# A three-stage decoder layer on eight cores: means and normalisations move from GpSimd and ScalarE to VectorE, and a sixth piece of the factors is summed there

## The chip, the cores and the metric

The kernel runs on all eight cores of one Trainium2 chip. Cores 0 to 3 are on one die, cores 4 to 7 on the other. Each core has five engines: TensorE (PE) multiplies matrices, VectorE (DVE), ScalarE (ACT) and GpSimd (POOL) compute element by element, and SyncE (SP) issues DMAs. GpSimd can issue DMAs too. Each engine takes its own instructions strictly in the order of the program, and waits at semaphores for the others. The metric is the device time of the slowest core, in microseconds (us).

## What is computed

Two cores share one of four batches; each gives 512 of its 1024 rows (tokens), four tiles of 128 rows. Nothing is exchanged between cores: the first half of the batch is computed on both where a later row needs it.

```python
x = x + mixer(layernorm(x))             # h = a*h + b over the tokens, a, b = tanh(x W + b), then h Wout
x = x + xattn(layernorm(x), ctx)        # energies of ctx (1024 x 1024), softmax, x @ attention^T
x = x + ffn(layernorm(x), factors)      # x @ sum of 8 factors (1024 x 1024 each) / sqrt(8) + bias
```

There are three layer normalisations: xn1 of the input, xn2 after the mixer and xn3 after the attention. Each needs the mean of a row and the power -0.5 of its variance.

## The kernel before

**Stages.** `projections` makes queries and keys of the context. `turn_xn1(0..7)` transposes the eight normalised tiles of the input (tiles 0 to 3 are the first half of the batch, 4 to 7 the core's own, kept in `rows`). `gates(0)` and `gates(1)` compute the tanh arguments, `scan` runs the recurrence, `energies(0..7)`, `exponentials`, `divide` and `turn_probs` make the transposed attention, and `mixer(0..3)` gives the first result, which `first_result` adds to `rows`. Then xn2 is normalised, transposed (`turn_xn2`) and split into a high and a low half of 16 bits (`high_xn2` on ScalarE, `low_xn2` on VectorE). `attend(t, h, ...)` multiplies tile t by half h of the attention, in 24 products of 128x512 each, cut in quarters of six. The same follows for xn3 and `ffn(t, h, ...)`.

**Order.** Every engine has a list of calls written out one by one; the list alone sets its order. `BANKS` says which results take turns in each of the eight PSUM banks: a result waits until the one ahead of it in its bank has been read (`banks_free`).

**The factors.** They are summed in eight pieces (two halves h of four parts a), seven additions each. A piece in `BY_DMA` is summed by DMAs that GpSimd issues and that add while they write (`add_factors`); each waits for the one before it on its piece. The others are loaded by SyncE into a place given by `STAGE_OF` and added by VectorE (`add_staged`). When the four pieces of a half are complete, `factors_max` (ScalarE) takes their largest value, `largest_spread`, `spread_largest` and `scale` make a scale of it, and `high_factors` and `low_factors` split the half.

**The statistics.** For xn1, VectorE takes mean and variance (`xn1_statistics`), GpSimd the power and a shift (`deviation(0..7)`), and ScalarE normalises (`normalise_x`). For xn2 and xn3, GpSimd divides the sum of the row (`mean`), ScalarE squares (`square`), GpSimd scales the sum of squares, takes the power and makes a shift (`deviation(8..15)`), and ScalarE normalises (`normalise_x1`, `normalise_x2`). GpSimd also adds the bias of the last stage to `rows` (`add_bias`, one tile of 128x1024 each).

## Time and profile before

| | |
|---|---|
| median of two runs | 203.54 us (203.53 to 203.56) |
| the profiled execution | 204.18 us |
| its span on the slowest core (core 5) | 202.6 us |
| spans, cores 0 to 3 | 195.8 to 196.4 us |
| spans, cores 4 to 7 | 198.3 to 202.6 us |
| TensorE busy, core 5 | 185.7 us, 92% |
| VectorE, ScalarE, GpSimd busy | 121.7, 101.4 and 53.2 us |

The span goes from the first to the last instruction of a core. What the run takes beyond it lies around the program. A busy share is an average over stages that have different limits, and a TensorE that is busy may still run at a lower clock: the granted clock, 1.00 for 2.4 GHz, stands beside it in the views by stretch. The profile's matmul rows overlap by some tenths of a microsecond, since ends are modelled; the distance between two starts tells more than a length.

### The profile page before, as it was taken

How to read it: one execution, taken by the hardware profiler on the slowest of the kernel's cores; microseconds unless marked ns; L12 is line 12 of the kernel's file. 1: busy time of each engine (PE TensorE's matmuls, PEld its weight loads, DVE VectorE, ACT ScalarE, POOL GpSimd, SP SyncE). 2: the span in 40 equal slices, each digit the busy share in tenths (PEclk: the TensorE clock that was granted, in tenths of full speed). 3: DMA queues.
4: the chain of work that ended last, by engine and by line, in shares of the span. 5: the costliest groups of instructions: out<-in, count | busy, mean ns of one | idle time of the engine just before them, and what ended most of it. 6: DMA issues, size and time to landing. Idle time of an engine off the chain costs nothing.

```text
span 202.6 us, 2632 instructions; the slowest of 8 cores (195.8 to 202.6 us)
## 1 busy us (share of the span) xinstructions
PE 185.7 (92%) x733; PEld 94.4 (47%) x733; DVE 121.7 (60%) x174; ACT 101.4 (50%) x122; POOL 53.2 (26%) x84
## 2 busy tenths in 40 slices
PE   7993799958999988999999969999999999999994
PEld 7441574515456534545634443544445454444472
DVE  1006668448977999995972724779997387410120
ACT  0005779999569999799700264329202928000000
POOL 1001425601311328482130263004004980000000
PEclk9999579999988888888888877888888888888887
DMA  5989999999999999999999999999800111101111
GB/s 96 267 264 359 279 382 340 298 268 279 274 273 279 275 272 282 312 309 271 271 277 276 341 335 270 272 319 333 209 13 3 52 52 52 52 3 52 52 52 52
DMA packets 13965, 44.14 MB, mean 218 GB/s; under 512 B 1680, under 2 KB 2448, under 8 KB 13952
## 3 DMA queue, kind: packets, MB, share of 16 engines
q1 hardware_dynamic: 10928, 32.97, 48.4%
q0 software_dynamic: 3024, 11.01, 27.3%
q8 instruction: 6, 0.10, 0.2%
q14 instruction: 7, 0.06, 0.1%
HBM read 41.88 MB, written 2.10 MB: 217 GB/s over the span
## 4 chain that ended last, share of the span: by engine, by line
PE 47%; DMA 28%; DVE 7%; issue 7%; ACT 4%; SPq 3%; POOL 2%; DVEq 0%; ACTq 0%; POOLq 0%
PE ps L702 37%; DMA qT<-f_in 13%; DMA stage<-f_in 10%; PE ps L696 6%; DMA front<-x_in 4%; PE ps L712 3%; DVE f_sum L606 2%; SPq L242 2%; PE ps L751 2%; ACT front L356 1%; DVE pt_lo L550 1%; DVE rows L568 1%; POOL rstd L306 1%; SPq L241 1%; DVE stats L515 1%
## 5 line engine op out<-in xcount | busy, mean ns | idle before, releaser
L702 PE MATMUL ps<-pt_hi,turned_b 128*128 128x512 f16 x128 | 47.3, 441 | 0.6 <-DVE pt_lo L550 0.5
L328 POOL DMA_DIRECT2D f_sum<-f_in x21 | 19.1, 971 | 37.8 <-DMA f_sum<-f_in 37.2
L702 PE MATMUL ps<-pt_lo,turned_b 128*128 128x512 f16 x64 | 28.2, 441 | 0.0
L702 PE MATMUL ps<-f_first,turned_a 128*128 128x512 f16 x96 | 26.6, 436 | 0.0
L702 PE MATMUL ps<-f_sum,turned_a 128*128 128x512 f16 (+1 forms) x120 | 25.4, 384 | 0.0
L702 PEld LDWEIGHTS ps<-pt_hi,turned_b 128*128 128x128 f16 x128 | 14.1, 110 | 20.3 <-issue 20.2
L606 DVE TENSOR_TENSOR f_sum<-f_sum,stage 128x1024 f32<-128x1024 f32 x18 | 22.0, 1224 | 2.4 <-DMA stage<-f_in 2.2
L384 ACT ACTIVATE front<-rows,minus_mean 128x1024 f32<-128x1024 f32 x8 | 9.1, 1143 | 25.1 <-POOL minus_mean L295 25.1
L696 PE MATMUL ps<-ident,front 128*128 128x128 f32 x96 | 15.6, 323 | 6.5 <-ACT front L356 6.2
L696 PEld LDWEIGHTS ps<-ident,front 128*128 128x128 f32 x96 | 13.7, 167 | 12.1 <-issue 11.8
L702 PEld LDWEIGHTS ps<-f_sum,turned_a 128*128 128x128 f16 x120 | 13.1, 109 | 12.4 <-issue 11.4
L306 POOL TENSOR_TENSOR rstd<-spread,minus_half 128x1 f32<-128x1 f32 x16 | 11.0, 690 | 26.6 <-DVE spread L522 25.4
L662 DVE SCALAR_TENSOR_TENSOR rows<-ps,w_s,rows 128x512 f32<-128x512 f32 x7 | 5.2, 749 | 20.6 <-PE ps L702 18.7
L732 PE MATMUL ps<-kT,qT 128*128 128x512 f32 x32 | 16.6, 656 | 0.6 <-ACT kT L350 0.6
L702 PEld LDWEIGHTS ps<-f_first,turned_a 128*128 128x128 f16 x96 | 10.4, 109 | 14.0 <-issue 13.8
L712 PE MATMUL ps<-turned_b,wqkT 128*128 128x512 f32 x32 | 16.6, 672 | 0.4 <-DMA turned_b<-ctx_in 0.4
L751 PE MATMUL ps<-turned_a,wabT 128*128 128x512 f32 x32 | 16.1, 634 | 0.0
L515 DVE BATCH_NORM_STATS2 stats<-front 128x6 f32<-128x512 f32 x8 | 5.1, 685 | 14.8 <-DMA front<-x_in 14.8
L356 ACT ACTIVATE front<-rows,shift,rstd 128x1024 f32<-128x1024 f32 x8 | 9.9, 1235 | 4.4 <-POOL shift L314 4.4
L606 DVE TENSOR_TENSOR f_sum<-f_sum,front 128x1024 f32<-128x1024 f32 x8 | 9.8, 1222 | 2.6 <-DMA front<-f_in 2.0
L540 DVE TENSOR_REDUCE neg_max<-ps 128x1 f32<-128x1024 f32 x8 | 9.6, 1214 | 2.8 <-PE ps L732 2.8
L702 PEld LDWEIGHTS ps<-pt_lo,turned_b 128*128 128x128 f16 x64 | 7.0, 110 | 8.9 <-issue 8.7
(88 smaller groups left out, 251.4 us busy)
## 6 DMA issues: line engine op xcount, KB each, us to landing
f_sum<-f_in POOLq DMA_DIRECT2D x21, 512.0 KB, 10.9
stage<-f_in SPq DMA_DIRECT2D x18, 512.0 KB, 23.0
f_sum<-f_in SPq DMA_DIRECT2D x8, 512.0 KB, 22.3
front<-f_in SPq DMA_DIRECT2D x8, 512.0 KB, 24.8
turned_b<-ctx_in SPq DMA_DIRECT2D x8, 256.0 KB, 6.6
front<-x_in SPq DMA_DIRECT2D x4, 512.0 KB, 10.0
rows<-x_in SPq DMA_DIRECT2D x4, 512.0 KB, 15.0
out<-rows SPq DMA_DIRECT2D x7, 256.0 KB, 2.1
```

What stands on the lines that cost most here:

```text
L306: gp.tensor_tensor(rstd[:, n:n + 1], spread[:, n:n + 1], minus_half[:, :], ALU.pow).then_inc(ln_rstd, 1)
L328: gp.dma_start(f_piece(h, a), f_in[h, a, r], accum_op=ALU.add).then_inc(f_added[h, a], 16)
L356: return nc.scalar.activation(dst, src, ACT.Identity, bias=shift[:, n:n + 1], scale=rstd[:, n:n + 1])
L384: nc.scalar.activation(front[:, t % 2, :], rows[:, t, :], ACT.Square, bias=minus_mean[:, n:n + 1], accum_out=squares[:, n:n + 1]).then_inc ...
L515: V.bn_stats(stats[:, n, 6 * h:6 * h + 6], src[:, h * HALF:(h + 1) * HALF]).then_inc(ln_parts, 1)
L540: V.tensor_reduce(neg_max[:, m:m + 1], pair(f"E{m}")[:, :], AX.X, ALU.max, negate=True)\
L606: V.tensor_tensor(f_piece(h, a), f_piece(h, a), staged(n), ALU.add)\
L696: last = nc.tensor.transpose(pair(event)[:, k * P:(k + 1) * P], src[:, k * P:(k + 1) * P], ident[:, :])
L702: done = mm(ps, stationary(a), moving(b), start=first and n == 0, stop=last and n == 2)
L712: last = mm(pair(f"Q{h}")[:, i * HALF:(i + 1) * HALF], wqkT[:, k, i, :], ctxT[:, h, k, :], start=k == 0, stop=k == KC - 1)
L732: last = mm(pair(f"E{m}")[:, h * HALF:(h + 1) * HALF], qT[:, m * P:(m + 1) * P], kT[:, h * HALF:(h + 1) * HALF], start=True, stop=True)
L751: done = mm(bank(f"G{g}"), wabT[:, k, :], xn1T[:, k, :], start=k == 0, stop=k == KD - 1)
```

## The change

`mean` and all of xn2's and xn3's normalisations move to VectorE, and so do xn1's for the tiles 0 to 3 (`normalise_front`). ScalarE keeps xn1's tiles 4 to 7, and now also scales the sum of squares behind each `square`, in an instruction of 128x1. GpSimd keeps the power, xn1's shifts for tiles 4 to 7, the bias and the DMAs. Two pieces of the factors are summed by DMA in place of three: 14 additions instead of 21, and 42 on VectorE instead of 35. The lists of all engines and the table of banks are new.

```diff
-BY_DMA = [(0, 3), (1, 2), (1, 3)]
+BY_DMA = [(0, 3), (1, 3)]
...
             def deviation(n):
...
-                    gp.wait_ge(squares_ready, n - XT + 1)
-                    gp.tensor_scalar(spread[:, n:n + 1], squares[:, n - XT:n - XT + 1], XN_SCALE ** -2 / D,
-                                     EPS * XN_SCALE ** -2, ALU.mult, ALU.add).then_inc(square_spread, 1)
                     gp.wait_ge(square_spread, n - XT + 1)
...
-                else:
-                    gp.tensor_scalar(shift[:, n:n + 1], minus_mean[:, n - XT:n - XT + 1], rstd[:, n:n + 1], None,
-                                     ALU.mult).then_inc(ln_shift, 1)
...
-            deviation(7), add_factors(10), mean(0), mean(1), add_factors(1), deviation(8), mean(2), mean(3)
...
+            add_factors(2), deviation(7), add_factors(8), deviation(8), deviation(9), add_factors(1), deviation(10)
+            add_factors(1), deviation(11), add_factors(2), deviation(12), deviation(13), deviation(14), deviation(15)
+            add_bias(0), add_bias(1), add_bias(2), add_bias(3)
...
+                act.wait_ge(squares_ready, n + 1)
+                nc.scalar.activation(spread[:, XT + n:XT + n + 1], squares[:, n:n + 1], ACT.Identity,
+                                     bias=small[:, :], scale=XN_SCALE ** -2 / D).then_inc(square_spread, 1)
...
-            def normalise_x1(t):
-
-                act.wait_ge(xn1_turned, FRONT)
-                if t >= 2:
-                    act.wait_ge(xn2_turned, t - 1)
-                normalise(XT + t, front[:, t % 2, :], rows[:, t, :]).then_inc(xn2_ready, 1)
...
+            def normalise_front(n):
+                dve.wait_ge(ln_rstd, n + 1)
+                V.tensor_scalar(front[:, n, :], front[:, n, :], moments[:, n, 0:1], rstd[:, n:n + 1], ALU.subtract,
+                                ALU.mult).then_inc(front_ready, 1)
...
+            def normalised(n):
+
+                dve.wait_ge(ln_rstd, XT + n + 1)
+                dve.wait_ge(squares_ready, n + 1)
+                return V.tensor_scalar(front[:, n % 2, :], rows[:, n % OWN, :], minus_mean[:, n:n + 1],
+                                       rstd[:, XT + n:XT + n + 1], ALU.add, ALU.mult)
...
+            xn1_statistics(0), xn1_statistics(1), xn1_statistics(2), normalise_front(0), xn1_statistics(3)
...
+            projections(1, 1), projections(1, 2), projections(1, 3), turn_xn1(0), turn_xn1(1), energies(0)
```

The order moves in many places. TensorE before, between the mixer's last product and the first product of the attention (L696 is a transpose, of `probs` or of `front`, which holds xn2; L732 energies; L702 a product of `attend`):

```order
L696 MATMUL ps<-ident,probs 128x128 [waits probs_ready,x1_ready]
L696 MATMUL ps<-ident,probs 128x128 x7
L732 MATMUL ps<-kT,qT 128x512 [waits x1_ready]
L732 MATMUL ps<-kT,qT 128x512
L696 MATMUL ps<-ident,front 128x128 [waits xn2_ready,pt_ready]
L696 MATMUL ps<-ident,front 128x128 x7
L732 MATMUL ps<-kT,qT 128x512 [waits pt_ready]
L732 MATMUL ps<-kT,qT 128x512
L696 MATMUL ps<-ident,front 128x128 [waits xn2_ready,pt_ready]
L696 MATMUL ps<-ident,front 128x128 x7
L702 MATMUL ps<-pt_hi,turned_b 128x512 [waits xn2T_ready,pt_ready]
```

Energies stand ahead of each of the two transposes of xn2. TensorE now, from `turn_probs(3)` to the first products of the mixer (L768, L769):

```order
L696 MATMUL ps<-ident,probs 128x128 [waits probs_ready,exp_done,gates_ready]
L696 MATMUL ps<-ident,probs 128x128 x7
L732 MATMUL ps<-kT,qT 128x512 [waits pt_ready]
L732 MATMUL ps<-kT,qT 128x512
L732 MATMUL ps<-kT,qT 128x512 [waits exp_done]
L732 MATMUL ps<-kT,qT 128x512
L768 MATMUL ps<-wqkT,mix_hs 128x512 [waits exp_done,mix_consts,mix_w_lo,hs_hi,hs_lo]
L769 MATMUL ps<-wqkT,mix_hs 128x512
```

Both energies, of blocks 6 and 7, have moved ahead of the mixer. Behind the mixer TensorE now has, up to the first product of the attention:

```order
L696 MATMUL ps<-ident,probs 128x128 [waits probs_ready,x1_ready]
L696 MATMUL ps<-ident,probs 128x128 x7
L696 MATMUL ps<-ident,probs 128x128 [waits probs_ready,x1_ready]
L696 MATMUL ps<-ident,probs 128x128 x7
L696 MATMUL ps<-ident,front 128x128 [waits xn2_ready,exp_done]
L696 MATMUL ps<-ident,front 128x128 x7
L696 MATMUL ps<-ident,front 128x128 [waits xn2_ready,pt_ready]
L696 MATMUL ps<-ident,front 128x128 x7
L702 MATMUL ps<-pt_hi,turned_b 128x512 [waits xn2T_ready,pt_ready]
```

Four transposes follow each other with nothing between them. VectorE before, from the four `first_result` (L568) to the first remainder of xn2 (L573); L606 is an addition of factors, L550 a remainder of the probabilities:

```order
L568 SCALAR_TENSOR_TENSOR rows,row_total<-ps,w_s,rows 128x1024 [waits mixer_done,residual_ready]
L545 RECIPROCAL row_inv<-row_sum 128x1 [waits exp_done]
L568 SCALAR_TENSOR_TENSOR rows,row_total<-ps,w_s,rows 128x1024 [waits mixer_done,residual_ready]
L606 TENSOR_TENSOR f_sum<-f_sum,stage 128x1024 [waits stage_loaded9,stage_added]
L568 SCALAR_TENSOR_TENSOR rows,row_total<-ps,w_s,rows 128x1024 [waits mixer_done,residual_ready] x2
L606 TENSOR_TENSOR f_sum<-f_sum,stage 128x1024 [waits stage_loaded10,stage_added]
L550 SCALAR_TENSOR_TENSOR pt_lo<-ps,pt_hi 128x8x128 [waits pt_hi_ready] x3
L606 TENSOR_TENSOR f_sum<-f_sum,front 128x1024 [waits stage_loaded5,stage_added]
L573 TENSOR_TENSOR turned_b<-ps,turned_b 128x1024 [waits xn2_hi]
```

An addition, three remainders of the probabilities and another addition stood between the last first result and xn2's remainder. VectorE now (L564 `first_result`, L514 `mean`, L525 normalisation, L602 addition of factors, L546 remainder of the probabilities, L569 the first remainder of xn2):

```order
L564 SCALAR_TENSOR_TENSOR rows,row_total<-ps,w_s,rows 128x1024 [waits mixer_done,residual_ready] x2
L514 TENSOR_SCALAR minus_mean<-row_total 128x1 [waits x1_ready] x2
L564 SCALAR_TENSOR_TENSOR rows,row_total<-ps,w_s,rows 128x1024 [waits mixer_done,residual_ready] x2
L514 TENSOR_SCALAR minus_mean<-row_total 128x1 [waits x1_ready]
L525 TENSOR_SCALAR front<-rows,minus_mean,rstd 128x1024 [waits ln_rstd,squares_ready]
L514 TENSOR_SCALAR minus_mean<-row_total 128x1 [waits x1_ready]
L602 TENSOR_TENSOR f_sum<-f_sum,stage 128x1024 [waits stage_loaded10,stage_added]
L525 TENSOR_SCALAR front<-rows,minus_mean,rstd 128x1024 [waits ln_rstd,squares_ready]
L602 TENSOR_TENSOR f_sum<-f_sum,front 128x1024 [waits stage_loaded5,stage_added]
L546 SCALAR_TENSOR_TENSOR pt_lo<-ps,pt_hi 128x8x128 [waits pt_hi_ready] x2
L541 RECIPROCAL row_inv<-row_sum 128x1 [waits exp_done]
L569 TENSOR_TENSOR turned_b<-ps,turned_b 128x1024 [waits xn2_hi]
```

Between the first results and the first remainder of xn2 there are now also three means and two normalisations, with two additions and two remainders of the probabilities.

## Rows read from the trace of the kernel before

**Rows 1.** page, part 1: busy us and share of the span by engine

```profile
...
PE 185.7 (92%) x733; PEld 94.4 (47%) x733; DVE 121.7 (60%) x174; ACT 101.4 (50%) x122; POOL 53.2 (26%) x84
```

**Rows 2.** every core: span and mean granted clock

```profile
...
core 0: 196.4 us, clock 0.834
...
core 5: 202.6 us, clock 0.840
...
core 7: 198.3 us, clock 0.854
```

**Rows 3.** core 0, stretches: PE PEld DVE ACT POOL, then clock, DMA share, GB/s

```profile
...
175.00:203.00 28.00, 18.26 (x109) 10.39 (x107) 3.22 (x5) 0.00 (x0) 0.00 (x0) 0.98 0.10 38
```

**Rows 4.** core 5, the same columns

```profile
...
35.00:54.00 19.00, 15.84 (x54) 8.02 (x55) 12.75 (x20) 17.50 (x20) 5.42 (x8) 1.00 1.03 282
54.00:175.00 121.00, 116.88 (x469) 56.86 (x468) 91.33 (x115) 68.96 (x89) 40.51 (x52) 0.81 0.81 228
```

**Rows 5.** core 5, TensorE in order of time: start us, length us, [idle before]

```profile
...
21.60 1.94 PE L696 MATMUL ps<-ident,front 128*128 128x128 f32 x8 [4.45 <-ACT front L356]
23.33 3.62 PE L712 MATMUL ps<-turned_b,wqkT 128*128 128x512 f32 x4
...
46.36 2.21 PE L696 MATMUL ps<-ident,f_first 128*128 128x128 f32 x16 [2.51 <-ACT gate_b L433]
...
57.44 1.23 PE L696 MATMUL ps<-ident,probs 128*128 128x128 f32 x8
58.49 2.27 PE L751 MATMUL ps<-turned_a,wabT 128*128 128x512 f32 x4
...
70.05 0.43 PE L765 MATMUL ps<-wqkT,mix_hs 128*128 128x512 f16 x1
...
85.53 0.42 PE L702 MATMUL ps<-pt_hi,turned_b 128*128 128x512 f16 x1
...
119.69 1.86 PE L696 MATMUL ps<-ident,front 128*128 128x128 f32 x8 [1.74 <-ACT front L356]
```

**Rows 6.** core 7, TensorE, the first product of the attention

```profile
...
85.56 0.42 PE L702 MATMUL ps<-pt_hi,turned_b 128*128 128x512 f16 x1
```

**Rows 7.** core 5, VectorE in order of time

```profile
...
16.89 1.29 DVE L515 BATCH_NORM_STATS2 stats<-front 128x6 f32<-128x512 f32 x2 [14.77 <-DMA front<-x_in]
...
18.70 1.29 DVE L515 BATCH_NORM_STATS2 stats<-front 128x6 f32<-128x512 f32 x2
...
26.92 1.29 DVE L515 BATCH_NORM_STATS2 stats<-rows 128x6 f32<-128x512 f32 x2 [2.75 <-DMA rows<-x_in]
...
132.21 0.29 DVE L621 TENSOR_SCALAR w_spread<-ones,w_most 128x128 f32<-128x128 f32 x1
...
162.94 1.36 DVE L621 TENSOR_SCALAR w_spread<-ones,w_most 128x128 f32<-128x128 f32 x1
```

**Rows 8.** VectorE by form: count | busy us, mean ns | idle before

```profile
...
L606 DVE TENSOR_TENSOR f_sum<-f_sum,stage 128x1024 f32<-128x1024 f32 x18 | 22.0, 1224 | 2.4 <-DMA stage<-f_in 2.2
...
L515 DVE BATCH_NORM_STATS2 stats<-front 128x6 f32<-128x512 f32 x8 | 5.1, 685 | 14.8 <-DMA front<-x_in 14.8
...
L568 DVE SCALAR_TENSOR_TENSOR rows<-ps,w_s,rows 128x1024 f32<-128x1024 f32 x4 | 5.0, 1270 | 0.0
```

**Rows 9.** core 5, ScalarE in order of time

```profile
...
30.22 1.24 ACT L356 ACTIVATE f_first<-rows,shift,rstd 128x1024 f32<-128x1024 f32 x1
...
51.09 1.17 ACT L411 ACTIVATE probs<-probs,row_inv 128x1024 f32<-128x1024 f32 x1
...
75.42 1.14 ACT L384 ACTIVATE front<-rows,minus_mean 128x1024 f32<-128x1024 f32 x1
```

**Rows 10.** core 5, GpSimd in order of time

```profile
...
80.00 0.57 POOL L306 TENSOR_TENSOR rstd<-spread,minus_half 128x1 f32<-128x1 f32 x1
...
159.55 6.97 POOL L334 TENSOR_TENSOR rows<-rows,fbias_all 128x1024 f32<-128x1024 f32 x3
```

**Rows 11.** page, part 6: DMAs issued by GpSimd, KB each, us to landing

```profile
...
f_sum<-f_in POOLq DMA_DIRECT2D x21, 512.0 KB, 10.9
```

166 lines of the change are left out of this document (81 added, 85 removed).

## The prediction

> **What bounds the kernel now.** I read the page's first part, then the spans of the cores, the granted clock by stretch, and TensorE in order of time. TensorE is busy 185.7 of 202.6 us [rows 1], and from the first product of the attention (85.53 us on core 5) it works almost without a break to the end [rows 5]: eight halves of the attention, eight of the last stage and some transposes. The change adds or removes no matrix product. So a gain must come from TensorE's waits, and there are two kinds. Ahead of the attention core 5 waits 4.45 us for the first normalised tile, then 2.51 us behind the gates [rows 5], and some more, all because VectorE, GpSimd and ScalarE form chains. Behind 85.53 us only core 5 has a wait worth the name, 1.74 us at 119.69. Core 7 starts the attention at 85.56 [rows 6] and ends its span at 198.3 [rows 2], so the stretch from there, without such waits, takes 112.7 us. Core 5 takes 202.6 - 85.53 = 117.1.
>
> The clock is the second thing to see. Core 5 is granted 1.00 up to 54 us and 0.81 after it [rows 4]; core 0 has fallen earlier but is at 0.98 in the last stretch [rows 3] and ends at 196.4 [rows 2]. Cores 4 to 7 set the time. Besides, a wait costs more than itself: behind the idle 4.45 us eight transposes take 1.94 us and four rows of projections 3.62, where full-clock transposes take 2.21 for sixteen, and behind the 1.74 us they take 1.86 instead of 1.23 [rows 5]. That is the lower of TensorE's two levels, 1.2 GHz. Of core 5's 4.4 us over core 7, some 2.5 are waits (with two of 0.3 to 0.5), and 1.9 is what the low level took.
>
> **The front.** The statistics of a tile take VectorE 18.70 - 16.89 = 1.81 us [rows 7]. The first normalisation now stands behind three of them: 16.89 + 5.4 = 22.3, where ScalarE started before at about 20. Its price isn't in the trace for 1024 elements. Below: 0.69, what 512 elements cost [rows 8]. Above: w_spread, the same kind of instruction on 128 elements, takes 0.29 [rows 7], which is one element per cycle and makes 1.2 for 1024, as the additions' 1.22 [rows 8]. I take 0.7, because w_spread took 1.36 once, and then ended where one of three bias additions of GpSimd (6.97 / 3 = 2.3 each, from 159.55) [rows 10] ended. So it goes another way than its neighbours, which did not wait, and its price at 128 elements need not carry to 1024; 1.2 stays the upper end. The Trainium skill (VectorE: DVE Perf Modes, The perf-mode tier table) has tensor_scalar in fp32 at twice tensor_tensor's rate, through two ports; by it the estimate would be (512 + 151) / 0.96 = 0.69 us, by the small row 1.2.
>
> The first transpose then starts at 23.4 instead of 21.6, the second at 25.8, and the third and fourth normalisation stand behind the statistics of tile 4, which wait for their DMA until 26.92 [rows 7]. In return all projections are finished by 17.2 + 3.4 = 20.6 and two energies (3.4 us) fit in between. With the low level again for some 3 us, turn_xn1(2) ends at 33. What then follows is ScalarE: six copies, three normalisations, four residuals, three steps of the mixer's weights, two tanh, two exponentials and the first division. Nearly this list ran before from 30.22 to 52.25 [rows 9], 22.0 us, without a pause, and it is no shorter now: the normalisations of tiles 0 to 3 that ScalarE loses stood mostly ahead of it. From 33 it ends at 55, and turn_probs(0) starts at 55.2. Before it started at 57.44 with one quarter of the gates (2.1 us to the next start, 2.27 long) more behind it [rows 5]. So the two orders are level here: 55.2 + 2.1 = 57.3. The freed ScalarE time and the filled TensorE wait are worth nothing at this point.
>
> From 55.2 TensorE has four transposes at 1.05, three quarters of gates and four energies at 2.1 each: 18.9 us, and mixer(0) starts at 74.1. It started at 70.05 before [rows 5], with 4.2 us of energies (blocks 6 and 7) still to do behind it. Level again, but here the order of work matters.
>
> **From the mixer to the attention.** Mixer(0) takes 1.05: 75.1. VectorE is still in an addition to 76.0. Two first results of 1.27 [rows 8]: 78.5. The means, now behind them: 78.8 at ScalarE. A square with its accumulator takes 1.13 [rows 9], the new instruction of 128x1 behind it between 0.19 and 0.6; I take 0.3 with its wait: 80.3. The power 0.57 [rows 10] and two hops: 81.0. VectorE is in the third and fourth first result until 81.5. Normalisation: 82.2. Transpose to 83.6. ScalarE meanwhile has the second square, an exponential, two copies, the third square (five at 1.1 and two small ones) and only then high_xn2(0): 86.3 to 87.3. VectorE has from 82.2 a mean, an addition, a normalisation, an addition and two remainders of the probabilities, 1.2 or 0.7 each: 87.9. Then low_xn2(0), 1.15: 89.05, and the first product of the attention at **89.3** instead of 85.5. The energies that used to fill this latency are gone from it, so TensorE is idle for about 6 us of the 15, in one piece of about 3.5 at the end. With the normalisation at 1.2 it is 90.3, and with fewer hops and a shorter front 87.
>
> Off the path: GpSimd loses eight means, eight scalings, twelve shifts. Its queue still holds deviation(8) behind the tenth accumulating DMA, the fifth of its piece. At 10.9 us each [rows 11] from 35 it is issued at 35 + 43.6 + 1.8 = 80.4 or, with two in flight in place of three, earlier; wanted is 80.3. Cost 0 to 1.
>
> **Behind the attention's start.** Seven more additions at 1.22, eight normalisations at 0.7 and eight means are about 15 us more on VectorE, beside TensorE's work, which hides them as long as each result comes in time. The tightest place: from the end of attend(2,1) VectorE has eleven additions (13.6 with their waits), three normalisations (2.1 to 3.6), two remainders of xn3, two updates of rows and three means, 20.7 to 22.3 us in all, before ffn(1,0) may start; TensorE gets there in two halves, three transposes and one half more, 22.1. So it fits, with 1.4 us to spare or 0.2 too little. I take 0. The loads come in time: seven transfers by accumulating DMA less, and the additions are later than before.
>
> **Sum.** 89.3 + 112.7 [rows 2, 6] = 202.0; the low clock level once behind the idle piece, 1.9 as on core 5: 203.9 as span, against 202.6. The profiled execution has 1.6 around its span, so 205.5 against 204.18; the median of the runs is 0.64 below that execution: **204.8**.
>
> **Rivals.** *VectorE becomes the bound (slower).* The place is the end of the attention. deviation(15) is directly followed by the bias additions on GpSimd, and normalise_x2(3) and the last three additions of factors fall beside them. If these wait as w_spread did [rows 7, 10], each loses up to 2.3 us; of the 7 us some 4 are spare: 3 remain. With a normalisation of 1.2, the start at 90.3 and 0.2 to 1 at ffn(1,0), it is 204.8 + 1.0 + 0.6 + 3 = 209.4. It decides from the point at which VectorE's list above exceeds 22.1 us. For it speaks the row of 1.36, against it that no two-input addition beside GpSimd's large ones is in the trace. The Trainium skill (SBUF — State Buffer, Who interferes with whom) has GpSimd locked out, or locking out, for a whole instruction both against two-port modes and against two SBUF inputs; by that rule the rival is certain in kind, and its 3 us depend on the margins only; the trace agrees as far as w_spread's 1.36 goes.
>
> *The front pays off (faster).* If VectorE's and ScalarE's chains run as much shorter as ScalarE's 12 lost normalisations suggest, the waits of 4.45 and 2.51 shrink by half and the low level goes, and the attention starts at 82 to 84: 83 + 112.7 + 0.9 = 196.6. Against it stands the list of 22 us on ScalarE.
>
> *The clock.* If cores 4 to 7 were granted in the last 26 us what core 0 is [rows 3], they would gain 0.19 of that: 204.8 - 4.9 = 199.9. Nothing in the change asks for it.
>
> *The change does not relieve GpSimd.* The queue holds deviation(8) as worked out above: 205.8.
>
> **How the numbers follow.** My forecast, the start of the attention 2 to 5 us later and a time of 201 to 207.6, has 0.60; GpSimd's queue 0.05 within it. VectorE as the bound 0.22, nearly all of it above 207.6. The front 0.10 and the clock 0.08, of which 0.13 is below 199.5. A measurement of this kernel can tell about 2% from no change, here 199.5 and 207.6. Low end: a start at 87 without the low level, 87 + 112.7 + 0.9 = 200.6, a little lower for the clock: 200. High end: the rival's 209.4, so 209.5. Faster 0.13, same 0.65, slower 0.22.
>
> **What would show it.** The first product of the attention at 89 on core 5 (87 to 91). TensorE idle about 6 us between mixer(0) and it, where it was under 3. A normalisation of 0.7 us. turn_probs(0) near 55. Eight halves at the same pace at 0.81. Wrong would be: an attention that starts before 86, a wait of more than 1 us at ffn(1,0) or at spread_largest(2), or the last additions stretched to over 2 us beside the bias.

## The result, and the profile after

| | before | after |
|---|---|---|
| median | 202.65 us (10 runs, 202.12 to 203.56) | 207.22 us (12 runs, 206.79 to 208.11) |
| profiled execution | 204.18 us | 206.79 us |
| first product of the attention, mean of the eight cores | 86.4 us | 90.0 us |
| mixer(0), mean of the eight cores | 70.9 us | 75.0 us |

The changed kernel is slower: ratio 1.022, 95% interval 1.019 to 1.025, so the loss is clear of zero, and whether it is above 2% is not settled. The times of experiments below stand beside the kernel before on their own chip (202.84, 202.46, 203.01 and 202.64 us in the four groups). In those groups many cores of an execution were granted a clock of 0.95 on average and others 0.83 to 0.85; the time is set by the latter, and single rows are compared at like clock, while means are over all eight cores.

First the page, part 1 (busy time and share by engine):

```profile
...
PE 185.7 (90%) x733; PEld 95.2 (46%) x733; DVE 144.1 (70%) x202; ACT 91.1 (44%) x118; POOL 42.8 (21%) x49
```

TensorE does the same work as in [rows 1]; VectorE has gone from 121.7 to 144.1 us, ScalarE from 101.4 to 91.1 and GpSimd from 53.2 to 42.8. Spans of four cores, to hold against [rows 2]:

```profile
...
core 0: 204.9 us, clock 0.842
...
core 4: 205.2 us, clock 0.843
core 5: 205.3 us, clock 0.834
```

Cores 0 and 1 are no longer granted the high level in the last stretch, as core 0 was before [rows 3], and end at 205; cores 6 and 7 now are (from 175 to 200 us 0.81 on core 0, 1.00 on cores 6 and 7). The kernel before is held against core 4 as well as core 5 below. Its span and its first product of the attention before:

```profile
...
core 4: 201.8 us, clock 0.847
...
87.95 0.42 PE L702 MATMUL ps<-pt_hi,turned_b 128*128 128x512 f16 x1
```

From that product to the end, core 4 took 201.8 - 87.95 = 113.85 before and 205.2 - 90.41 = 114.8 now, core 5 115.1. TensorE of core 5 in order of time (start, length, idle before), which answers to [rows 5]:

```profile
...
22.99 1.06 PE L696 MATMUL ps<-ident,front 128*128 128x128 f32 x8 [2.51 <-DVE front L506]
...
56.37 1.12 PE L696 MATMUL ps<-ident,probs 128*128 128x128 f32 x8
...
75.18 0.44 PE L768 MATMUL ps<-wqkT,mix_hs 128*128 128x512 f16 x1
...
78.66 0.42 PE L768 MATMUL ps<-wqkT,mix_hs 128*128 128x512 f16 x1 [1.21 <-DVE rows L564]
...
81.59 2.45 PE L696 MATMUL ps<-ident,probs 128*128 128x128 f32 x16 [0.60 <-DVE rows L564]
84.39 1.25 PE L696 MATMUL ps<-ident,front 128*128 128x128 f32 x8 [0.35 <-ACT probs L373]
87.78 1.25 PE L696 MATMUL ps<-ident,front 128*128 128x128 f32 x8 [2.13 <-DVE pt_lo L546]
90.20 0.58 PE L702 MATMUL ps<-pt_hi,turned_b 128*128 128x512 f16 x1 [1.18 <-DVE turned_b L569]
...
170.21 1.74 PE L702 MATMUL ps<-f_first,turned_a 128*128 128x512 f16 x6 [0.78 <-DVE turned_a L582]
```

There are four waits between mixer(0) and the attention and one at its start: 1.21, 0.60, 0.35, 2.13 and 1.18, 5.5 us in 15.0, where core 5 before had 0.40 and 1.00. Behind it there is a single wait, 0.78 us at ffn(3,0), in 115 us. How full the engines are in those stretches, core 5 (from and to, length, then busy us of PE, PEld, DVE, ACT, POOL, then clock, DMA share, GB/s), before:

```profile
...
70.05:85.53 15.48, 13.85 (x58) 7.09 (x57) 15.36 (x20) 13.54 (x18) 8.02 (x15) 0.81 1.05 289
...
118.00:125.00 7.00, 5.31 (x20) 3.07 (x21) 2.23 (x2) 5.68 (x7) 4.09 (x7) 0.66 1.02 301
```

and after:

```profile
...
56.37:75.18 18.81, 18.81 (x61) 10.02 (x60) 14.16 (x17) 16.48 (x23) 3.47 (x5) 0.82 1.05 299
75.18:90.20 15.02, 9.55 (x49) 5.48 (x48) 14.72 (x23) 10.35 (x17) 4.61 (x6) 0.81 1.04 284
...
90.00:100.00 10.00, 9.79 (x45) 6.01 (x46) 9.58 (x10) 8.28 (x13) 4.13 (x3) 0.71 1.03 271
```

Between mixer(0) and the attention VectorE was busy 15.36 of 15.48 us already before. A mean share of 60% [rows 1] hid that. The low level of the clock shows in two places: before, behind core 5's wait of 1.74 us [rows 5] (0.66 from 118 to 125 us, where cores 4, 6 and 7 had 0.81), and after, behind the idle piece ahead of the attention (0.71; 0.66 to 0.76 on the eight cores). ScalarE, and VectorE's first result, in the changed kernel:

```profile
...
72.57 1.10 ACT L373 ACTIVATE probs<-ps,neg_max 128x1024 f32<-128x1024 f32 x1
...
79.75 1.15 ACT L362 ACTIVATE front<-rows,minus_mean 128x1024 f32<-128x1024 f32 x1 [3.63 <-DVE minus_mean L514]
...
87.40 1.00 ACT L423 ACTIVATE turned_b<-ps 128x1024 f16<-128x1024 f32 x1
...
77.04 1.28 DVE L564 SCALAR_TENSOR_TENSOR rows<-ps,w_s,rows 128x1024 f32<-128x1024 f32 x1
```

The first row is exponentials(5), the second square(0), the third high_xn2(0), with no idle time between the last two: from 79.75 to 88.40, 8.65 us of ScalarE's list. The remainder on VectorE and the attention stand directly behind it. The fourth row is first_result(0), which VectorE takes up when an addition of factors has ended.

At the other end VectorE meets the bias additions of GpSimd. VectorE, core 5:

```profile
...
155.44 2.84 DVE L525 TENSOR_SCALAR front<-rows,minus_mean,rstd 128x1024 f32<-128x1024 f32 x1
158.20 3.37 DVE L602 TENSOR_TENSOR f_sum<-f_sum,stage 128x1024 f32<-128x1024 f32 x1
161.50 1.21 DVE L582 TENSOR_TENSOR turned_a<-ps,turned_a 128x1024 f16<-128x1024 f32 x1
162.63 2.23 DVE L602 TENSOR_TENSOR f_sum<-f_sum,stage 128x1024 f32<-128x1024 f32 x1
164.79 0.74 DVE L658 SCALAR_TENSOR_TENSOR rows<-ps,w_s,rows 128x512 f32<-128x512 f32 x1
165.45 2.71 DVE L602 TENSOR_TENSOR f_sum<-f_sum,front 128x1024 f32<-128x1024 f32 x1
```

and GpSimd's four additions, from 154.79 to 167.08:

```profile
...
154.79 12.29 POOL L315 TENSOR_TENSOR rows<-rows,fbias_all 128x1024 f32<-128x1024 f32 x4 [0.27 <-POOL rstd L291]
```

The normalisation (L525), 0.81 us elsewhere, takes 2.84, and the additions of factors (L602), 1.22 elsewhere, take 1.69 each, 2.23 and 2.71. The remainder from PSUM (L582) at 161.50 and the result (L658) keep their 1.21 and 0.74 in the midst of them. Lost by VectorE: 2.03 + 0.93 + 1.01 + 1.49 = 5.5 us. GpSimd's four take 3.1 us each, where three took 2.3 each beside less of VectorE's work [rows 10].

### The profile page after: what moved, and what is told of

Its sections match the earlier page's. It is cut to its first block, busy times and chain, and to the rows that moved or that the text cites. A ratio compares the mean times of both kernels' runs of the same rounds, so it can differ in the third digit from the quotient of the medians.

```text
span 205.3 us, 2642 instructions; the slowest of 8 cores (200.3 to 205.3 us)
## 1 busy us (share of the span) xinstructions
PE 185.7 (90%) x733; PEld 95.2 (46%) x733; DVE 144.1 (70%) x202; ACT 91.1 (44%) x118; POOL 42.8 (21%) x49
## 4 chain that ended last, share of the span: by engine, by line
PE 51%; DVE 17%; issue 12%; DMA 7%; SPq 5%; ACT 4%; POOL 2%; DVEq 1%; ACTq 0%; POOLq 0%
PE ps L702 37%; DMA rows<-x_in 7%; DVE f_sum L602 7%; PE ps L696 6%; PE ps L754 4%; PE ps L732 3%; DVE stats L481 2%; SPq L242 2%; DVE neg_max L536 2%; SPq L246 1%; POOL rstd L291 1%; DVE pt_lo L546 1%; ACT turned_a L391 1%; DVE rows L564 1%; SPq L241 1%
## 5 line engine op out<-in xcount | busy, mean ns | idle before, releaser
L702 PE MATMUL ps<-pt_hi,turned_b 128*128 128x512 f16 x128 | 46.8, 442 | 1.2 <-DVE turned_b L569 1.2
L291 POOL TENSOR_TENSOR rstd<-spread,minus_half 128x1 f32<-128x1 f32 x16 | 14.9, 930 | 86.9 <-ACT spread L365 57.2
L702 PE MATMUL ps<-pt_lo,turned_b 128*128 128x512 f16 x64 | 28.3, 442 | 0.0
L602 DVE TENSOR_TENSOR f_sum<-f_sum,stage 128x1024 f32<-128x1024 f32 x20 | 27.6, 1379 | 0.5
L702 PE MATMUL ps<-f_first,turned_a 128*128 128x512 f16 x96 | 26.0, 436 | 0.8 <-DVE turned_a L582 0.8
L702 PE MATMUL ps<-f_sum,turned_a 128*128 128x512 f16 (+1 forms) x120 | 25.4, 384 | 0.0
L702 PEld LDWEIGHTS ps<-pt_hi,turned_b 128*128 128x128 f16 x128 | 14.0, 110 | 20.4 <-issue 20.3
L443 ACT ACTIVATE woutT<-f_sum 128x1024 f32<-128x1024 f32 x8 | 8.4, 1055 | 29.5 <-DVE f_sum L602 29.3
L696 PE MATMUL ps<-ident,front 128*128 128x128 f32 x96 | 14.8, 308 | 6.3 <-DVE front L506 3.8
L309 POOL DMA_DIRECT2D f_sum<-f_in x14 | 13.0, 948 | 35.4 <-DMA f_sum<-f_in 34.1
L702 PEld LDWEIGHTS ps<-f_sum,turned_a 128*128 128x128 f16 x120 | 13.0, 109 | 12.4 <-issue 11.4
L732 PE MATMUL ps<-kT,qT 128*128 128x512 f32 x32 | 17.9, 710 | 0.0
L696 PEld LDWEIGHTS ps<-ident,front 128*128 128x128 f32 x96 | 12.8, 158 | 9.9 <-issue 9.3
L702 PEld LDWEIGHTS ps<-f_first,turned_a 128*128 128x128 f16 x96 | 10.3, 108 | 15.1 <-issue 15.0
L712 PE MATMUL ps<-turned_b,wqkT 128*128 128x512 f32 x32 | 14.2, 597 | 1.1 <-DMA turned_b<-ctx_in 1.1
L658 DVE SCALAR_TENSOR_TENSOR rows<-ps,w_s,rows 128x512 f32<-128x512 f32 x7 | 5.2, 745 | 13.9 <-PE ps L702 13.9
L602 DVE TENSOR_TENSOR f_sum<-f_sum,front 128x1024 f32<-128x1024 f32 x9 | 12.5, 1385 | 0.2
L315 POOL TENSOR_TENSOR rows<-rows,fbias_all 128x1024 f32<-128x1024 f32 x4 | 12.3, 3101 | 0.3 <-POOL rstd L291 0.3
```

The costliest lines, as they stand in the source:

```text
L291: gp.tensor_tensor(rstd[:, n:n + 1], spread[:, n:n + 1], minus_half[:, :], ALU.pow).then_inc(ln_rstd, 1)
L309: gp.dma_start(f_piece(h, a), f_in[h, a, r], accum_op=ALU.add).then_inc(f_added[h, a], 16)
L315: gp.tensor_tensor(rows[:, t, :], rows[:, t, :], fbias_all[:, :], ALU.add).then_inc(bias_added, 1)
L602: V.tensor_tensor(f_piece(h, a), f_piece(h, a), staged(n), ALU.add)\
L696: last = nc.tensor.transpose(pair(event)[:, k * P:(k + 1) * P], src[:, k * P:(k + 1) * P], ident[:, :])
L702: done = mm(ps, stationary(a), moving(b), start=first and n == 0, stop=last and n == 2)
```

## Experiments

The changed kernel was run again, as the base of one group.

> The changed kernel once more, unaltered, beside the three others of this group on the same chip: 206.8 to 208.1 as measured at first, 4 to 5 us over the kernel before. It is the base for the three others.

Measured 205.53 us (6 runs, 205.10 to 207.76) against 203.01: +2.5, where the first group had +4.6. Its cores at the low clock show the same starts (89.8 on core 2) and the same five waits. They end earlier, 113.7 us behind that start on core 2 in place of 115.1: they were granted 0.89 in place of 0.81 from 180 us on.

**The parts alone, in the old order.** First the engines: the lists, banks and transfers of the kernel before, with the moved means and normalisations (excerpts).

```diff
-high_probs(4), square(1), normalise_x1(0), high_probs(5), normalise_x1(1)
+high_probs(4), square(1), high_probs(5)                      (ScalarE)
+... first_result(1), mean(0), mean(1), add_staged(1), first_result(2), first_result(3), mean(2), mean(3)
+    add_staged(1), normalise_x1(0), low_probs(3), ...        (VectorE)
```

> The kernel before with its own order of TensorE, its banks, its three pieces by DMA and its 35 additions; only the means, the normalisations of xn2 and xn3 and those of xn1's tiles 0 to 3 are on VectorE, and the scaling of the squares on ScalarE, as in the changed kernel. Theory O (the loss lies in the order, with both last energies ahead of the mixer): VectorE and ScalarE only trade work, mixer(0) and the first product of the attention start within 1 us of where they did before (70 to 72.5 and 85.5 to 88), time 201 to 204 where the kernel before has 202.7. Theory V (the work moved to VectorE lengthens its chain from the first results to xn2 by itself): two normalisations, four means and the front's four are 6 to 7 us more on VectorE ahead of the attention, which starts at 89 or later, and the time is 205.5 or more.

Measured 207.28 us (5 runs, 206.97 to 208.23) against 202.84: Theory V. Mixer(0) starts at 70.9 in the mean, as before, the attention at 89.0. TensorE of core 6, then how full the engines are between mixer(0) and the attention:

```profile
...
84.08 1.25 PE L699 MATMUL ps<-ident,front 128*128 128x128 f32 x8 [1.36 <-DVE pt_lo L548]
...
162.78 1.74 PE L705 MATMUL ps<-f_first,turned_a 128*128 128x512 f16 x6 [1.69 <-DVE turned_a L584]
```

```profile
...
71.46:89.43 17.97, 13.88 (x58) 7.07 (x57) 17.49 (x26) 12.88 (x20) 4.74 (x6) 0.81 1.04 296
```

VectorE is busy 17.49 of 17.97 us there, 2.1 more than before, and the attention comes 2.5 later. The second row of TensorE, 1.69 us at ffn(1,0), is another wait for VectorE. The two make 4.2 of the 4.4 us.

Then the sixth piece alone:

```diff
-BY_DMA = [(0, 3), (1, 2), (1, 3)]
+BY_DMA = [(0, 3), (1, 3)]
-attended(3, 0), add_staged(7), attended(3, 1), add_staged(1), low_xn3(2)
+attended(3, 0), add_staged(9), attended(3, 1), add_staged(2), low_xn3(2)
```

> The kernel before with the sixth piece of the factors on VectorE alone: 42 additions in place of 35, the seven new ones all behind the start of the attention, 14 accumulating DMAs in place of 21. Theory O: VectorE has room there, and the time stays within 1 us of the kernel before (202.7), the start of the attention unmoved. Theory V: 8.6 us more on VectorE make a wait at ffn(1,0) or at the scale of the second half, 1 to 4 us, 204 to 206.5.

Measured 207.38 us (5 runs; four at 207.04 to 208.15, one at 197.99 in which no core was held at the low clock): Theory V. The attention starts where it did (86.1), and TensorE of core 5 shows the place:

```profile
...
161.96 2.61 PE L702 MATMUL ps<-f_first,turned_a 128*128 128x512 f16 x6 [3.84 <-DVE turned_a L586]
```

A wait of 3.84 us at ffn(1,0). Both together in the old order:

> The moved engines and the sixth piece of the factors together, in the order, the banks and the stages of the kernel before (the seven new additions where the run with the sixth piece alone had them, and with its table of places). If the two costs add (4.4 us by the engines, 4.5 by the sixth piece, each alone over the kernel before): 211 to 212.5, and the new order of the changed kernel is worth about 4.5 us, since it ends at 207.2. If both costs are the same wait seen twice: 207 to 208.5, and the new order is worth nothing.

Measured 214.32 us (4 runs, 213.82 to 214.57) against 203.01, more than the sum: 11.3 where 4.4 + 4.5 were counted. Core 3:

```profile
...
168.42 1.86 PE L704 MATMUL ps<-f_first,turned_a 128*128 128x512 f16 x4 [5.85 <-DVE turned_a L583]
```

The attention starts at 89.6 in the mean and the wait at ffn(1,0) is 5.85, 1.69 + 3.84 and a little. So the two parts cost 11 us in the old order, with the additions placed as in the run before, and the new order gives 9 of them back (205.53 on the same chip). Theory O had put the loss into the new order; it does not come from there.

**Undoing the parts in the new order.** The sixth piece back to GpSimd's DMAs:

```diff
-BY_DMA = [(0, 3), (1, 3)]
+BY_DMA = [(0, 3), (1, 2), (1, 3)]
-add_staged(1), mean(7), add_staged(1), low_xn3(1), add_staged(1), normalise_x2(3), add_staged(1), low_xn3(2), ...
+mean(7), low_xn3(1), normalise_x2(3), low_xn3(2), ...
```

> The changed kernel with the sixth piece given back to the DMAs of GpSimd: 35 additions on VectorE, the seven last ones left out, 21 accumulating DMAs; all other orders as changed. If the sixth piece costs what its wait shows: the wait of 0.78 at the last stage is gone, the start of the attention stays at 90, time 206 to 206.4. If seven accumulating DMAs more hold GpSimd's powers or slow the loads: 207 or more. If VectorE's load set the time: 204 or below.

Measured 210.43 us (4 runs, 207.60 to 210.98) against 202.46: the second reading, at a place I had not named. TensorE, then VectorE, core 5:

```profile
...
124.12 0.45 PE L795 MATMUL ps<-ident,w_spread 128*128 128x128 f32 x1 [10.73 <-DVE w_spread L617]
```

```profile
...
122.29 1.23 DVE L602 TENSOR_TENSOR f_sum<-f_sum,stage 128x1024 f32<-128x1024 f32 x1 [6.26 <-DMA stage<-f_in]
```

The scale of the first half waits 10.73 us, because VectorE waits for loads (6.26 here, with others between). Core 5 had a mean clock of 0.91; on core 2, at 0.83, the wait is 2.86, and there it is another that comes last. VectorE waits for ScalarE's largest value, and ScalarE for the piece that is summed by DMA:

```profile
...
122.03 1.06 ACT L443 ACTIVATE woutT<-f_sum 128x1024 f32<-128x1024 f32 x1 [3.90 <-DMA f_sum<-f_in]
```

With three pieces taking turns, the seventh addition of piece (0, 3) is issued 19th in place of 13th. So at least two things hold the first half back, which the new order wants early: the late piece, and the loads. That the seven more accumulating DMAs slow those loads is inferred. And the run does not price the sixth piece by itself. The means and the normalisations of xn2 and xn3, and the scaling of the squares, back (xn1's tiles 0 to 3 stay on VectorE; ScalarE's list):

```diff
-divide(5), square(0), square(1), exponentials(6), high_probs(4), high_probs(5), square(2), high_xn2(0)
+divide(5), square(0), square(1), normalise_x1(0), high_probs(4), exponentials(6), normalise_x1(1), high_probs(5), high_xn2(0)
```

> The changed kernel (its order, its banks, its sixth piece, xn1's first four tiles on VectorE) with the means of xn2 and xn3 and the scaling of squares back on GpSimd and the normalisations of xn2 and xn3 back on ScalarE: 8 normalisations and 8 means, 7.7 us, less on VectorE. Theory V2: VectorE has 2.2 us less between mixer(0) and the attention and 4.4 less behind it, so the attention starts 1.5 to 2 us earlier (88 to 88.5) and the wait at ffn(3,0) is gone: 204.5 to 205.5. If ScalarE, which gets them back, is as full there: the start stays at 90 and the time at 206.5 to 207.5.

Measured 210.95 us (6 runs, 208.59 to 213.65) against 203.01; the attention at 92.0 in the mean. TensorE, core 5:

```profile
...
87.34 3.52 PE L730 MATMUL ps<-ident,front 128*128 128x128 f32 x16 [3.39 <-ACT probs L406]
...
96.89 1.65 PE L730 MATMUL ps<-ident,probs 128*128 128x128 f32 x8 [3.06 <-ACT probs L411]
```

Its two longest waits are for ScalarE, for exponentials and for a division. So ScalarE has no room for them in this list, though it is busy 44% on average. In the new order neither part can be taken back by itself.

**The energies.** Their return behind the mixer:

```diff
-turn_probs(3), energies(6), energies(7), mixer(0), mixer(1), ..., turn_xn2(0), turn_xn2(1), attend(0, 0, 0, 0)
+turn_probs(3), energies(6), mixer(0), mixer(1), ..., turn_xn2(0), energies(7), turn_xn2(1), attend(0, 0, 0, 0)
```

> The changed kernel with one call moved on TensorE: the energies of block 7 stand between the two first transposes of xn2 again, not ahead of the mixer. Theory O: mixer(0) starts 2.1 us earlier, the energies lie in the waits of 2.13 and 1.18 us ahead of the attention, which starts at about 88.3 in place of 90.2; time 205.2 to 205.8 where the changed kernel has 207.2. Theory V (VectorE and ScalarE set the start of the attention by themselves, whatever TensorE does): the start stays at 90 and so does the time, within 0.6 us.

Measured 206.30 us (4 runs; three at 205.49 to 207.30, one at 196.67 without a core at the low clock); attention at 89.0 in the mean, 0.5 earlier than in the repeated changed kernel (89.5), most of whose cores had a like clock. Nearer to V. TensorE, core 5, an execution at the high clock:

```profile
...
72.28 0.38 PE L768 MATMUL ps<-wqkT,mix_hs 128*128 128x512 f16 x1 [2.12 <-ACT probs L373]
...
89.03 0.38 PE L702 MATMUL ps<-pt_hi,turned_b 128*128 128x512 f16 x1 [1.36 <-DVE turned_b L569]
...
163.46 1.46 PE L702 MATMUL ps<-f_first,turned_a 128*128 128x512 f16 x6 [1.90 <-DVE turned_a L582]
```

The first row is mixer(0). It now waits 2.12 us for ScalarE: M0 follows E5 in its bank, and exponentials(5) has to read it first. Then both energies (excerpts; on ScalarE high_xn2(0) also stands ahead of square(2)):

```diff
+turn_probs(3), mixer(0), mixer(1), energies(6), mixer(2), ..., turn_xn2(0), energies(7), turn_xn2(1)   (TensorE)
+mean(3), low_probs(4), normalise_x1(1), low_probs(5), inverse(6), low_xn2(0), energy_max(7), add_staged(2)   (VectorE)
```

> The changed kernel with the energies of block 6 between the second and third product of the mixer and those of block 7 between the first transposes of xn2; on VectorE the largest value of block 6 stands behind two first results, and the remainders of the probabilities and of xn2 stand ahead of the additions of factors; on ScalarE xn2's first copy stands ahead of the third square. Theory O: mixer(0) at 71, attention at 85.5 to 87, time 202.5 to 204.5, so most of the 4.6 us are given back. Theory V: the start stays above 88.5 and the time above 205.5.

Measured 207.81 us (4 runs, 200.32 to 209.09); attention at 91.4. Theory V again, with a wait of 3.44 at the same place:

```profile
...
75.21 0.42 PE L768 MATMUL ps<-wqkT,mix_hs 128*128 128x512 f16 x1 [3.44 <-ACT probs L373]
```

**The bank of the mixer.**

```diff
-"... P2 E5 M0 M2 P4 ...", "... P3 M1 M3 P5 ...", "... E4 E7 Y2 ...", "... P1 E6 Y0 ..."
+"... P2 E5 M2 P4 ...", "... P3 M3 P5 ...", "... E4 M1 E7 Y2 ...", "... P1 M0 E6 Y0 ..."
```

Besides the banks, TensorE has the energies where the run before had them, and on VectorE two additions stand later: one behind low_states, one from ahead of the first results to behind mean(3).

> The changed kernel with the mixer's first two results in other banks: M0 behind P1 and M1 behind E4, so that mixer(0) no longer waits until the exponentials of block 5 have read their bank; both last energies stand behind the first products of the mixer, as in the run before, and on VectorE low_states stands ahead of an addition. The additions of factors around the first transposes of xn2 stay where they were. Theory B (the bank of E5 holds the mixer back, and ScalarE reaches exponentials(5) only at 73 to 75): mixer(0) at 72.5 in place of 75.2, the energies hidden, the attention 2 to 2.5 us earlier than in the changed kernel, at 87.5 to 88.5; time 204.7 to 205.5. Theory C (what follows the mixer on VectorE sets the start whatever the mixer does): the mixer starts earlier but the attention not before 89.3, and the time is 206.5 or more.

Measured 206.99 us (8 runs, 205.18 to 208.16) against 202.46: Theory C. TensorE, core 2:

```profile
...
72.13 0.42 PE L768 MATMUL ps<-wqkT,mix_hs 128*128 128x512 f16 x1 [1.41 <-DVE mix_hs L645]
...
75.89 3.13 PE L732 MATMUL ps<-kT,qT 128*128 128x512 f32 x4 [1.50 <-DVE rows L564]
```

Mixer(0) starts at 72.13, 3 us earlier than in the changed kernel at like clock, and the attention at 92.26, 2 us later: the energies wait 1.50 for M0 in their turn, their 4.2 us now lie between the two, and one addition more stands between the first results and the attention.

Now three additions behind the first remainder of xn2, and high_xn2(0) ahead of square(2):

```diff
-mean(3), add_staged(2), normalise_x1(1), add_staged(1), low_probs(4), low_probs(5), inverse(6), low_xn2(0)
+mean(3), normalise_x1(1), low_probs(4), low_probs(5), inverse(6), low_xn2(0), energy_max(7), add_staged(2)
```

> The run before this one, with three additions of factors moved behind the first remainder of xn2 on VectorE, and xn2's first copy ahead of the third square on ScalarE. Theory B and C together (both the bank and VectorE's list hold): the attention at 86 to 87 and a time of 203.5 to 204.5; if the bank alone held, no more than 0.5 us better than the run before this one; if VectorE alone held, the same start with the mixer at 72.5 as with it at 75.

Measured 206.73 us (4 runs, 199.98 to 207.35). The attention starts at 87.5 in the mean. At the low clock (cores 4 and 5) it starts at 88.7 and 89.6, against 89.8 and 89.9 in the repeated changed kernel, and nothing of it arrives at the end: from there core 5 takes 116.2 us, against 113.7.

```profile
...
89.58 0.42 PE L702 MATMUL ps<-pt_hi,turned_b 128*128 128x512 f16 x1 [0.28 <-issue]
...
92.42 1.25 PE L696 MATMUL ps<-ident,probs 128*128 128x128 f32 x8 [1.11 <-ACT probs L378]
...
103.38 1.25 PE L696 MATMUL ps<-ident,front 128*128 128x128 f32 x8 [1.31 <-DVE front L525]
```

Behind the attention's start, where the additions now stand, there are waits of 1.11 and 1.31 us that the changed kernel does not have.

**VectorE's additions.** In the old order with the engines changed, the three additions between mixer(0) and xn2's first remainder are moved behind the second (excerpts, with two of the three):

```diff
-mean(3), add_staged(1), normalise_x1(0), low_probs(3), low_probs(4), normalise_x1(1), low_probs(5), add_staged(1), low_xn2(0)
+mean(3), normalise_x1(0), low_probs(3), low_probs(4), normalise_x1(1), low_probs(5), low_xn2(0)
-low_xn2(1), normalise_x1(3), add_staged(1), inverse(6)
+low_xn2(1), normalise_x1(3), add_staged(4), inverse(6)
```

> The run with the engines' change alone in the old order (207.3), with the three additions of factors that stand between mixer(0) and xn2's first remainder on VectorE moved behind xn2's second remainder. Theory V2 (between mixer(0) and the attention VectorE is full: 15.4 of 15.5 us in the kernel before, 17.5 of 18.0 with the moved work): 3.4 us less work there bring the attention from 18.0 to 15 to 16 us behind mixer(0), and the time to 204.5 to 205.5, with the wait ahead of ffn(1,0) left. Theory H (the longer chain of hops from a square over ScalarE's scaling, GpSimd's power and VectorE to the transpose is what costs): the attention stays at 17.5 to 18 us behind mixer(0), the time at 207.

Measured 211.59 us (5 runs, 211.05 to 211.81) against 203.01. The start does what V2 says, the time does not. Core 0:

```profile
...
72.43 0.44 PE L771 MATMUL ps<-wqkT,mix_hs 128*128 128x512 f16 x1
...
87.24 0.44 PE L705 MATMUL ps<-pt_hi,turned_b 128*128 128x512 f16 x1
...
102.47 1.94 PE L699 MATMUL ps<-ident,probs 128*128 128x128 f32 x8 [4.09 <-ACT probs L378]
```

14.8 us from mixer(0) to the attention in place of 18.0, and then 4.09 us for a division, whose reciprocal stands behind the four additions that now stand together there: over its own base it is 8.6 us, where it was 4.4 without the help.

Additions on 8 columns, in the changed kernel and in the kernel before:

```diff
-V.tensor_tensor(f_piece(h, a), f_piece(h, a), staged(n), ALU.add)
+w = 8 if n < 11 else F_ROWS * HALF
+V.tensor_tensor(f_piece(h, a)[:, 0:w], f_piece(h, a)[:, 0:w], staged(n)[:, 0:w], ALU.add)
```

> The changed kernel with its first eleven additions of factors, all those ahead of the first product of the attention, on 8 of 1024 columns each: the same instructions in the same order with the same waits, but 12 us less work on VectorE; part of the sums of the factors is left out. Theory V2 (VectorE's work ahead of the attention sets its start): mixer(0) moves little, since ScalarE stands ahead of it, but the attention starts 12 to 13 us behind it in place of 15.0, at 86 to 87.5 on the cores granted 0.81. Theory S (ScalarE and TensorE set it alone): within 0.7 us of 90.

> The kernel before with its first eleven additions on 8 columns in the same way. Here TensorE has no wait in the last 8 us ahead of the attention and still energies to do, so if TensorE bounds it there, the attention stays within 1 us of 15.5 us behind mixer(0); if VectorE (15.4 of 15.5 us busy) bounded it, it comes 2 to 3 us earlier.

Measured 197.79 and 207.16 us, and 202.38 and 203.22 (2 runs each; the kernel before 198.13 to 204.45), too few to tell a change. The starts tell more. Changed kernel, core 4:

```profile
...
72.93 0.38 PE L769 MATMUL ps<-wqkT,mix_hs 128*128 128x512 f16 x1 [0.41 <-issue]
...
87.83 0.59 PE L703 MATMUL ps<-pt_hi,turned_b 128*128 128x512 f16 x1 [1.32 <-DVE turned_b L569]
```

In the changed kernel the attention starts at 88.3 in the mean against 89.5 in the repeat, between what V2 and S said; in the kernel before at 14.4 us behind mixer(0) in place of 15.5, between the two readings there. So eleven additions cut short, 12 us less on VectorE, of which three or four stand between mixer(0) and the attention, are worth 1.2 and 1.1 us. V2 falls as the sole cause. That ScalarE's list of 8.65 us, which stands right beside it, is the other is inferred. The front:

```diff
-V.tensor_scalar(front[:, n, :], front[:, n, :], moments[:, n, 0:1], ...)
+V.tensor_scalar(front[:, n, 0:8], front[:, n, 0:8], moments[:, n, 0:1], ...)
```

> The changed kernel with the four normalisations of xn1's tiles 0 to 3 on 8 of 1024 columns: 2.9 us less on VectorE at the front, and the first 1024 elements of these rows are not normalised beyond them. If the front on VectorE pushes everything back: turn_xn1(0) 0.7 us earlier, mixer(0) and the attention 1 to 2 us earlier than 75 and 90. If the statistics, the loads and ScalarE's list stand between: mixer(0) and the attention within 0.5 us of where they were.

Measured 206.69 and 207.24 us, the attention at 89.65: 0.4 earlier than in the first profile, and mixer(0) within 1. The work of the front normalisations is not the cause.

**The end.**

```diff
-gp.tensor_tensor(rows[:, t, :], rows[:, t, :], fbias_all[:, :], ALU.add)
+gp.tensor_tensor(rows[:, t, 0:8], rows[:, t, 0:8], fbias_all[:, 0:8], ALU.add)
```

> The changed kernel with the four bias additions of GpSimd on 8 of 1024 columns each; 1016 columns of the result go without the bias. Theory L (additions and normalisations of VectorE are stretched by GpSimd's large additions): the four additions and the normalisation beside them take 1.22 and 0.81 us again in place of 1.7 to 2.7 and 2.84, 5.5 us in all, and the wait of 0.78 at the last stage is gone; time 0.8 to 1.2 us less than the changed kernel, 206.0 to 206.4, since the rest of the 5.5 us was spare. Theory V (VectorE sets the end): 3 us or more less, 204 or below.

Measured 204.92 us (4 runs; three at 204.56 to 205.91, one at 192.91 without a core at the low clock) against 202.46. That is between what L and V said, and the changed kernel was not run on this chip, so the time saved at the low clock is not priced. By form (count, busy us, mean ns, idle before), this run and then the changed kernel:

```profile
...
L602 DVE TENSOR_TENSOR f_sum<-f_sum,stage 128x1024 f32<-128x1024 f32 x20 | 24.4, 1221 | 0.5
...
L525 DVE TENSOR_SCALAR front<-rows,minus_mean,rstd 128x1024 f32<-128x1024 f32 x8 | 6.5, 810 | 0.6 <-POOL rstd L291 0.6
```

```profile
...
L602 DVE TENSOR_TENSOR f_sum<-f_sum,stage 128x1024 f32<-128x1024 f32 x20 | 27.6, 1379 | 0.5
...
L525 DVE TENSOR_SCALAR front<-rows,minus_mean,rstd 128x1024 f32<-128x1024 f32 x8 | 8.5, 1064 | 0.6 <-POOL rstd L291 0.6
```

Every addition is at 1.22 and every normalisation at 0.81 again, so the stretching comes from GpSimd's large additions. What it costs depends on TensorE's clock. Core 5 here, at the high level, takes 188.3 - 87.26 = 101.0 us from the attention's start to the end; core 5 of the run with the energies back, at the same level and with the bias whole, takes 193.7 - 89.03 = 104.7. It has waits of 1.25, 0.66 and 1.90 us (the last is the third row of that run above), all three gone here, and together 3.8 us, the whole difference. At 0.81 the same stretching shows in one wait of 0.78.

```diff
-low_xn3(2), add_staged(1), result(0, 0), add_staged(1), result(1, 0), low_xn3(3), largest_spread(2)
+low_xn3(2), low_xn3(3), add_staged(1), result(0, 0), add_staged(1), result(1, 0), largest_spread(2)
```

> The changed kernel with one call moved on VectorE: the remainder of xn3's last tile stands ahead of the last two additions and two results, of which GpSimd's bias additions stretch one to 2.7 us. The wait of 0.78 us at ffn(3,0) goes; the additions end 1.2 us later, and with them the scale of the second half, for which ffn(0,1) may wait 0.3 to 0.8. Time 0.3 to 0.8 us less than the changed kernel, or the same.

Measured 198.93 and 208.61 us (2 runs), which settles nothing on the time. The wait at ffn(3,0), 1.90 us at this high clock, is gone, and TensorE of core 5 waits 2.70 for the scale instead:

```profile
...
164.65 0.30 PE L795 MATMUL ps<-ident,w_spread 128*128 128x128 f32 x1 [2.70 <-DVE w_spread L617]
```

Put behind the remainder, the additions hold the largest value of the second half.

## Why the prediction came out as it did

The sign and the range held (207.2 in 200.0 to 209.5); the size did not: +1.3 was forecast from 203.54 to 204.8, +4.6 measured. The step that failed is in the sum, where the kernel before was taken as it stood in one profiled execution. Point by point:

- **The front.** 0.7 us for a normalisation, measured 0.81; 23.4 for the first transpose, 22.99; 55.2 for turn_probs(0), 56.37. Level to about 1 us, as said. The Trainium skill (VectorE: DVE Perf Modes, The perf-mode tier table) gave an estimate of 0.69. At one element a cycle it would have been 1.2, so the trace agrees with the page's doubled rate, 0.12 above the estimate.
- **The mixer.** 74.1 forecast, 75.18 measured: TensorE was indeed busy all the time from 56.37, which was 1.2 later than forecast. With less work ahead of it the mixer would not have started as much earlier, since it waits 2.1 to 3.4 us for exponentials(5) in the runs with the energies moved back. I didn't read the new table of banks for this.
- **From the mixer to the attention.** 89.3 forecast, 90.2 measured; 6 us of idle TensorE, measured 5.5. The 0.9 was there from the start of the stretch: the list began at 76.0, when VectorE leaves an addition, and the first result started at 77.04. From there 13.3 us were forecast and 13.2 passed. My list had no wait for a bank at turn_xn2(1), which waits 2.13 for low_probs(4). It costs nothing here, as TensorE waits another 1.18 behind it, for low_xn2(0). My reason, that the energies no longer fill this latency, did not stand: giving them back moved the attention 0.5 earlier in one run and 1.3 later in the other. VectorE is full in these 15 us, and ScalarE from the first square on, and they hand work to each other; relieving VectorE alone gave 1.2 us in one run, and 3 us that were taken back behind the start in another. Which of the two sets the start was not separated.
- **Behind the attention's start: the term that was mis-sized.** I took 112.7 from core 7 and 1.9 for the low clock, 114.6; core 5 took 115.1. The low level came as forecast, 0.71 from 90 to 100 us. But for the kernel before I let 117.1 of core 5 stand and so counted a gain of 2.5. That stretch holds core 5's own wait of 1.74 and low level behind it (0.66), which cores 4 and 6 did not have: they wait 1.15 once, which I had passed over, keep 0.81 and take 113.85. The profiled execution (204.18) is 1.5 above the median of ten (202.65), while the changed kernel's median is 0.4 above its profiled one. I had moved both by -0.64, and these two account for 2.0 of the 3.3 us that the forecast change fell short of the measured one; 0.9 is the later start and 0.5 the longer stretch, 0.1 goes the other way. Held against core 4's start and stretch before (87.95, 113.85), the starts and stretches after (90.2 to 90.4, 114.8 to 115.1) give +3.4 to +3.5: no gain behind the attention's start, but a loss of about 1.
- **VectorE as the bound, beside GpSimd.** I took 0 of it. The stretching came about, with additions over 2 us, which I had named as a sign of being wrong: 5.5 us where the rival had 7, and 0.78 of it reached TensorE. So the rival's mechanism was there and its price was mostly spare, at this clock; at the high clock the rival's 3 us would have been near (3.7). The Trainium skill (SBUF — State Buffer, Who interferes with whom) has instructions with two SBUF inputs or in a two-port mode shut out by GpSimd, and those with at most one SBUF input not. The trace agrees on both sides, with L602 and L525 stretched and L582 and L658, which read PSUM, at their 1.21 and 0.74.
- **The front pays off**, **GpSimd's queue**: neither came; GpSimd waited 2.11 us for ScalarE ahead of deviation(8), at 81.53. **The clock**: cores 6 and 7 got the high level at the end, 4 and 5 did not, and core 0 lost what it had [rows 3]. The time goes by the slowest, so nothing was gained. In the repeat the slowest cores of the profiled execution had 0.89 at the end, and it is 1.4 us shorter there.

That the range held owes something to luck. The time lies 2.4 above the forecast of 204.8: 0.9 by the start, 0.5 by the stretch behind it and 1.1 on the way from the profiled execution to the median. The upper end had been reckoned from other terms, a normalisation of 1.2 us and 3 us beside the bias additions.

What stays open: which order would let the mixer start at 71 with the moved work, and what part of the +4.6 is the clock of the chip in that group, since the repeat gave +2.5. No run that computes the whole result beat the kernel before.

## What to carry to other kernels

Read the busy share of each engine in the stretch between two events on TensorE's path, not over the span: 60% was 99% where the change put its work. Price a forecast against several cores and several executions of the kernel before; an odd wait in the one profiled is not a gain in store. And where a change moves work and its order together, neither half may be judged alone: here the parts cost 11 us in the old order, and the new order with either of them taken back was 8 us over the kernel before in place of 2.5 to 4.6. To find what a late start costs, look for the last of the waits ahead of it: a wait with another behind it may cost nothing.

## What the hardware showed

GpSimd's large additions between SBUF operands stretch VectorE's two-input SBUF additions from 1.22 to as much as 2.7 us and a 0.81 us normalisation to 2.84, leave instructions that read PSUM alone (1.21 and 0.74), and are themselves stretched from 2.3 to 3.1 us. At the high clock of TensorE this cost about 3.7 us (104.7 against 101.0); at the low one it shows in a wait of 0.78, as the slower TensorE comes later to what VectorE makes. A normalisation on 8 columns takes 0.29 us and on 1024 columns 0.81. In the changed kernel, behind 5.5 us of waits in 15, the eight cores were granted 0.66 to 0.76 on average from 90 to 100 us; core 5 had 0.81 before that and after it.
